# 4-bit feed-forward: sum and difference with the magic number moved from VectorE to GpSimd, with buffers for two turns in flight

## The chip, the core and the metric

The kernel runs on one core of one Trainium2 chip. Its engines are TensorE (PE in the profile, its weight loads PEld), VectorE (DVE), ScalarE (ACT), GpSimd (POOL) and SyncE (SP); each takes its instructions in the order in which they are written, and semaphores join them. The metric is the device time of one execution in microseconds (us). Three runs of the kernel before took 1095.93, 1098.14 and 1101.17 us; the median is 1098.14.

## The reference, cut to what matters

The program is a network of four layers on 2048 tokens of 128 numbers. Each layer normalises its input and adds an attention and a feed-forward part. The change lies in layer 2, whose attention is linear (queries and keys through `elu + 1`) and whose feed-forward part multiplies matrices quantised to 4 bits in blocks of 16:

```python
def fp4_quant_dequant(x):
    xb = x.reshape(shape[:-1] + (shape[-1] // 16, 16))
    scale = jnp.max(jnp.abs(xb), axis=-1, keepdims=True) / 6.0
    scale = jnp.maximum(scale, jnp.float32(1e-12))
    xn = xb / scale
    idx = jnp.searchsorted(_MID, jnp.abs(xn))
    q = _GRID[idx] * jnp.sign(xn) * scale      # grid 0, 0.5, 1, 1.5, 2, 3, 4, 6
    return q.reshape(shape)
...
gate = fp4_linear(x, w_gate)                   # both operands quantised
y = fp4_linear(x, w_up)
h = jax.nn.silu(gate) * y                      # 352 columns a token
return fp4_linear(h, w_down)
```

The kernel rounds to the grid without a search: u is x over its block's scale, the magic number is a power of two taken from the exponent of u (at least 1) times 1.5 x 2^22, and (u + magic) - magic leaves u rounded to the step of the grid. The product with the block's scale gives the result.

## The kernel before, in words

The program runs its phases one after the other, and no engine begins a phase before all have ended the one before. The change lies in `second_phase`, layer 2 as a whole. Its 2048 tokens are 16 tiles of 128 (`NT`); a chunk c is four tiles (512 tokens), a turn g is two tiles (`G = 2`, eight turns).

The phase has three stretches. In the first, VectorE normalises the input, TensorE turns it and projects each chunk to queries, keys and values, ScalarE takes exponentials and ReLUs, and VectorE joins these (`query(c)`, L1649, writes qT; `key_bias(c)`, L1656, writes z; `key(c)`, L1662, writes k). Between them VectorE quantises the same normalised input xn in two halves of 1024 columns: `scale(i)` (L1685 to L1688: block maximum big, its inverse inv), `divide(i)` (L1691 to L1693: u, the mask of its exponent, the magic number), `quantise(i)` (L1696, L1697: the sum and the difference). GpSimd multiplies by the scale (L1618, xq). There is one set of buffers for both halves, so `scale(1)` waits for the first product.

In the second stretch the loop of `average(g)` (L1702 to L1708: den, rden, y) and `move(g)` (L1716) runs attention out turn by turn, between TensorE's `attend`, `turn_y` and `project_y`; `quantise(1)` stands in it behind `average(1)`. TensorE turns xq, and ScalarE takes it to xqT.

The third stretch is the feed-forward loop. For each turn VectorE multiplies two tiles of SiLU and up product to h (L1758, one operand in PSUM), adds finished tiles of earlier turns to x (L1721, one operand in PSUM), and calls `fp4_steps` with no output: nine instructions on 704 columns (L1285 to L1293), each waiting for the one ahead of it (`own.step`). GpSimd waits for the last of them and makes the product hq (L1624). u and big have two buffers, magic and inv one. TensorE turns hq (`turn_h`, L1468), ScalarE copies it, and TensorE projects it down (`project_down`, L1476). The order on TensorE lets the transposes of a turn run two turns behind its gate product:

```python
for i in range(1, NT + 2 * G + 1):
    if i < NT:
        gate_up(i)
    if 2 * G <= i < NT + 2 * G:
        turn_h(i - 2 * G)
    if i > 2 * G:
        project_down(i - 2 * G - 1)
```

`fp4_steps` with an output quantises the weights in the attention phase of layer 1 as well. Phase three, L1775 on, is layer 3; its GpSimd work (L2004 to L2015) and its tensor_scalar of VectorE (L2066) are named below for their durations. The functions that the change touches follow.

## Time and profile before

| what | value |
|---|---|
| median of three runs | 1098.14 us |
| the profiled execution | 1099.57 us |
| its span in the trace | 1097.80 us |
| busy share: TensorE, VectorE, ScalarE, GpSimd | 83%, 75%, 57%, 13% |
| 902.9 to 955.8 us of the span (stretches one and two of phase two) | VectorE busy 44.51 of 52.90 us, TensorE 37.38, GpSimd 9.19 |
| 955.8 to 1014.0 us (feed-forward loop, to the last GpSimd product) | VectorE busy 53.16 of 58.20 us, TensorE 36.99, GpSimd 11.10 |
| 1014.0 to 1019.4 us (last transposes, products, additions) | TensorE busy 5.00 of 5.40 us, VectorE 0.88 |

The times on the left of a timeline row are microseconds from the start of the span. A busy share says how long an engine held instructions, not whether anything waited for it. Names in the rows lose their numbers, so f_u is any of phase two's u buffers; f_ stands for phase two, g_ for phase three.

### The profile page before, as it was taken

To read this page: it belongs to the slowest core of one execution; us is meant where nothing else is said; L and a number is where in the kernel's file an instruction comes from. 1 tells how busy PE (TensorE), PEld (TensorE's weight loads), DVE (VectorE), ACT (ScalarE), POOL (GpSimd) and SP (SyncE) were. 2 spreads that over 40 slices of the span, in tenths; PEclk is the share of its full clock that TensorE was granted. 3 is DMA by queue.
4 is the path that set the end of the run, shared out by engine and by line. 5 is a ranking of instruction groups with operands and counts; after the bars stand their busy time and mean duration, and the time that the engine had idled before them with its cause. 6 is when DMAs were issued, how large, how long until landed. Compare 5 with 4: busy or idle time off the path is not lost. (4 is left out here: it accounts for less than half of the span.)

```text
span 1097.8 us, 22355 instructions
## 1 busy us (share of the span) xinstructions
PE 910.5 (83%) x8663; PEld 478.4 (44%) x8663; DVE 823.3 (75%) x1674; ACT 622.6 (57%) x1318; POOL 137.4 (13%) x146
## 2 busy tenths in 40 slices
PE   5279999999999986975399999999889987765698
PEld 4112222222222215873145554555457765544478
DVE  6599999999999921546488878877825668798587
ACT  4307888888878884434327767767742336232362
POOL 3005500000000061750000000000000002022122
PEclk9658999999999998996659999999988998888699
DMA  4553624214214032752741333333000000000001
GB/s 135 182 99 80 153 72 99 61 40 99 60 41 100 1 80 84 238 171 94 235 108 35 87 82 93 87 83 93 3 1 6 1 1 1 1 0 1 3 6 34
DMA packets 60538, 78.27 MB, mean 71 GB/s; under 512 B 18696, under 2 KB 44065, under 8 KB 60386
## 3 DMA queue, kind: packets, MB, share of 16 engines
q1 hardware_dynamic: 52482, 52.87, 19.3%
q0 software_dynamic: 6896, 23.07, 7.2%
q8 instruction: 69, 1.13, 0.4%
q10 hardware_dynamic: 1056, 0.91, 0.3%
q14 instruction: 35, 0.29, 0.1%
HBM read 51.37 MB, written 17.90 MB: 63 GB/s over the span
## 5 line engine op out<-in xcount | busy, mean ns | idle before, releaser
L792 DVE TENSOR_REDUCE a_negmax<-a_mbank 128x1 f32<-128x1024 f32 (+4 forms) x640 | 487.9, 817 | 77.0 <-PE a_mbank L624 37.4
L756 ACT ACTIVATE a_probs<-a_ebank 128x512 f32<-128x512 f32 (+3 forms) x896 | 434.6, 554 | 182.1 <-PE a_ebank L645 92.8
L617 PE MATMUL a_mbank<-a_moving,a_still 48*128 48x512 bf16 (+4 forms) x1280 | 261.6, 377 | 40.7 <-DMA a_bias_a<-trow 17.6
L645 PE MATMUL a_ebank<-b_moving,b_still 50*128 50x512 bf16 (+4 forms) x1280 | 264.0, 358 | 21.8 <-ACT a_probs L756 19.8
L668 PE MATMUL a_acc<-a_probs,a_slot_v 128*32 128x512 f32 (+3 forms) x1792 | 219.9, 563 | 1.1 <-ACT a_probs L756 1.1
L645 PEld LDWEIGHTS a_ebank<-b_moving,b_still 58*64 58x64 bf16 (+1 forms) x1280 | 84.7, 101 | 251.8 <-ACT a_probs L756 203.9
L617 PEld LDWEIGHTS a_mbank<-a_moving,a_still 56*64 56x64 bf16 (+1 forms) x1280 | 69.4, 103 | 107.5 <-DVE a_negmax L792 64.2
L654 PE MATMUL a_ebank<-a_bias_b,anti 64*64 64x176 bf16 (+4 forms) x1728 | 85.7, 227 | 0.0
L654 PEld LDWEIGHTS a_ebank<-a_bias_b,anti 64*64 64x64 bf16 x1728 | 68.1, 108 | 8.8 <-issue 0.2
L624 PE MATMUL a_mbank<-a_bias_a,anti 64*64 64x176 bf16 (+3 forms) x576 | 65.3, 239 | 0.0
L668 PEld LDWEIGHTS a_acc<-a_probs,a_slot_v 128*32 128x32 f32 x1792 | 35.3, 108 | 51.4 <-issue 39.1
L1614 POOL TENSOR_TENSOR f_xb<-x,b_row 128x512 f32<-128x512 f32 x4 | 4.9, 1258 | 404.1 <-SPq L1308 404.1
L922 POOL DMA_INDIRECT expert<-in_expert_rows,expert_at x23 | 22.4, 973 | 250.0 <-PE a_mbank L617 244.8
L1250 DVE SCALAR_TENSOR_TENSOR x<-m_yp,m_w,x 128x128 f32<-128x128 f32 x128 | 36.0, 344 | 21.3 <-PE m_yp L1176 21.3
L1032 ACT ACTIVATE m_hid<-m_hp,expert 128x128 f32<-128x128 f32 x92 | 26.3, 368 | 39.2 <-PE m_hp L976 39.2
L1208 ACT ACTIVATE m_hid<-m_hp,b 128x512 f32<-128x512 f32 x32 | 22.0, 687 | 46.1 <-PE m_hp L1167 46.1
L1176 PEld LDWEIGHTS m_yp<-w,m_hid 128*128 128x128 f32 x256 | 33.7, 192 | 15.5 <-issue 14.8
L624 PEld LDWEIGHTS a_mbank<-a_bias_a,anti 64*64 64x64 bf16 x576 | 34.6, 114 | 2.5
L1167 PE MATMUL m_hp<-xnT,w 128*128 128x512 f32 x64 | 34.8, 630 | 0.0
L1176 PE MATMUL m_yp<-w,m_hid 128*128 128x128 f32 x256 | 33.9, 275 | 0.0
L1109 POOL DMA_INDIRECT spread_rows<-m_y,m_token x23 | 24.6, 1068 | 32.1 <-DVE m_y L1082 27.5
L976 PE MATMUL m_hp<-m_xT,expert 128*128 128x128 f32 x184 | 26.5, 290 | 1.5 <-issue 1.5
(360 smaller groups left out, 1136.8 us busy)
## 6 DMA issues: line engine op xcount, KB each, us to landing
a_slot_v<-vo SPq DMA_DIRECT2D x16, 512.0 KB, 5.2
stack<-s_parts SPq DMA_DIRECT2D x16, 384.0 KB
b_moving<-stack SPq DMA_DIRECT2D x64, 96.0 KB, 3.3
b_still<-stack SPq DMA_DIRECT2D x32, 192.0 KB, 4.2
a_still<-stack SPq DMA_DIRECT2D x62, 96.0 KB, 2.6
a_moving<-stack SPq DMA_DIRECT2D x62, 96.0 KB, 2.8
stack<-s_parts SPq DMA_DIRECT2D x16, 256.0 KB
a_bias_b<-trow SPq DMA_DIRECT2D x32, 66.0 KB, 4.3
```

The lines of the kernel that those rows point to most:

```text
L617: last = nc.tensor.matmul(mbank[COLS * c:COLS * (c + 1), bank, lo - left:hi - left], S.a_still[rows, pr, at[c]:at[c] + COLS], S.a_moving[r ...
L624: last = nc.tensor.matmul(mbank[COLS * c:COLS * (c + 1), bank, first - left:end - left], turn, bias_a[mine, pr, first + shift:end + shift] ...
L645: last = nc.tensor.matmul(ebank[COLS * c:COLS * (c + 1), s % NE, lo:512], S.b_still[rows, buf, pr, at:at + COLS], S.b_moving[rows, buf, h, ...
L654: last = nc.tensor.matmul(ebank[HALF * c:HALF * (c + 1), s % NE, first:end], turn, bias_b[mine, buf, pr, part, first - at:end - at], start ...
L668: last = nc.tensor.matmul(acc[32 * j:32 * (j + 1), lo:512], slot_v[:, buf, j, kt, :], probs[:, g % 2, j, lo:512], start=kt == 0, stop=g + ...
L756: nc.scalar.activation(probs[:, g % 2, j, lows[g]:512], ebank[:, s % NE, lows[g]:512], ACT.Exp).then_inc(p_full, 1)
L792: nc.vector.tensor_reduce(to[:, at:at + 1], mbank[:, (index - 1) % NM, 0:right - left], AX.X, ALU.max, negate=True).then_inc(m_empty, 1)
L976: last = nc.tensor.matmul(hp[:, b % 2, m * P:(m + 1) * P], hidden_w(b, m), xT[:, b % 2, :], start=True, stop=True)
L1032: last = nc.scalar.activation(hid[:, b % 2, m, :], hp[:, b % 2, m * P:(m + 1) * P], ACT.Relu, bias=bias1(b, m))
L1167: nc.tensor.matmul(hp[:, i % HB, :], w1[:, e, :], S.xnT[:, c * CH:(c + 1) * CH], start=True, stop=True).then_inc(h_full, 1)
L1176: last = nc.tensor.matmul(yp[:, i % 2, t * P:(t + 1) * P], hid[:, i % 2, t * P:(t + 1) * P], w2[:, e, 0, :], start=True, stop=True)
L1250: last = nc.vector.scalar_tensor_tensor(S.x[:, CT * c + t, :], yp[:, i % 2, t * P:(t + 1) * P], w[:, CT * c + t, e:e + 1], S.x[:, CT * c + ...
```

## The change

The sum and the difference with the magic number go from VectorE to GpSimd, in the quantising of h and of the input; VectorE stops at the magic number. The input is quantised with the same function as h (`fp4_scale`), so that `divide` is no longer a step of its own behind `key(0)` and `key(3)` but stands in `scale`. Both halves of the input, and both turns in flight of h, have their own u, magic and big.

```diff
-def fp4_steps(nc, own, src, out, blocks, tmp):
+def fp4_scale(nc, own, src, blocks, tmp):
...
-    own.step(V.tensor_scalar(magic, magic, 1.0, 1.5 * 2.0 ** 22, ALU.max, ALU.mult))
+    return V.tensor_scalar(magic, magic, 1.0, 1.5 * 2.0 ** 22, ALU.max, ALU.mult)
+
+
+def fp4_steps(nc, own, src, out, blocks, tmp):
...
+    own.step(fp4_scale(nc, own, src, blocks, tmp))
     own.step(V.tensor_tensor(u, u, magic, ALU.add))
-    rounded = V.tensor_tensor(u, u, magic, ALU.subtract)
-    if out is None:
-        return rounded
-    own.step(rounded)
-    return V.tensor_tensor(wide(out), wide(u), spread(big), ALU.mult)
+    own.step(V.tensor_tensor(u, u, magic, ALU.subtract))
+    return V.tensor_tensor(fp4_wide(out), fp4_wide(u), tmp["big"][:, 0:blocks].unsqueeze(2).to_broadcast([P, blocks, FP4]),
+                           ALU.mult)
...
+        inv = sb("inv", [P, HALF // FP4])
+        halves = [{"inv": inv, "u": sb(f"xu{i}", [P, HALF]), "magic": sb(f"xmagic{i}", [P, HALF]),
+                   "big": sb(f"xbig{i}", [P, HALF // FP4])} for i in range(2)]
+        turns = [{"inv": inv, "u": sb(f"u{i}", [P, G * F]), "magic": sb(f"magic{i}", [P, G * F]),
+                  "big": sb(f"big{i}", [P, G * F // FP4])} for i in range(2)]
...
+            def round_off(n, tmp):
+                u, magic = tmp["u"][:], tmp["magic"][:]
+                nc.gpsimd.tensor_tensor(u, u, magic, ALU.add).then_inc(raised, 1)
+                pool.wait_ge(raised, n + 1)
+                nc.gpsimd.tensor_tensor(u, u, magic, ALU.subtract).then_inc(rounded, 1)
+                pool.wait_ge(rounded, n + 1)
+
             for i in range(2):
-                pool.wait_ge(xu_ready, i + 1)
...
+                pool.wait_ge(x_scaled, i + 1)
+                round_off(i, halves[i])
...
             for g in range(NG):
-                pool.wait_ge(rounded, g + 1)
+                pool.wait_ge(h_scaled, g + 1)
+                round_off(2 + g, turns[g % 2])
...
             def scale(i):
                 if i == 0:
                     dve.wait_ge(xn_ready, NT)
-                else:
-                    dve.wait_ge(xq_ready, i)
...
+                fp4_scale(nc, own, src(i), HALF // FP4, halves[i]).then_inc(x_scaled, 1)
+                dve.wait_ge(x_scaled, i + 1)
...
-            divide(0)
             query(1)
             key(1)
             key_bias(2)
-            quantise(0)
...
-            divide(1)
             for g in range(NG + 2):
...
-                if g == 1:
-                    quantise(1)
...
-                if g == 0:
-                    dve.wait_ge(xq_ready, 2)
-                fp4_steps(nc, own, h[:, g % 2, :], None, G * F // FP4, turns[g % 2]).then_inc(rounded, 1)
-                dve.wait_ge(rounded, g + 1)
+                fp4_scale(nc, own, h[:, g % 2, :], G * F // FP4, turns[g % 2]).then_inc(h_scaled, 1)
+                dve.wait_ge(h_scaled, g + 1)
```

What stands on VectorE in the first stretch before, from query(0) to query(2) (qT is query, z is key_bias, k is key; f2_ is phase two):

```order
L1649 SCALAR_TENSOR_TENSOR f2_qT<-f2_expo,f2_relu 128x512
L1656 TENSOR_TENSOR f2_z<-f2_lq,b_row 128x512
L1662 SCALAR_TENSOR_TENSOR f2_k<-f2_expo,f2_relu 128x512
L1691 TENSOR_TENSOR f2_u<-xn,f2_inv 128x1024
L1692 TENSOR_SCALAR f2_magic<-f2_u 128x1024
L1693 TENSOR_SCALAR f2_magic<-f2_magic 128x1024
L1649 SCALAR_TENSOR_TENSOR f2_qT<-f2_expo,f2_relu 128x512
L1662 SCALAR_TENSOR_TENSOR f2_k<-f2_expo,f2_relu 128x512
L1656 TENSOR_TENSOR f2_z<-f2_lq,b_row 128x512
L1696 TENSOR_TENSOR f2_u<-f2_u,f2_magic 128x1024
L1697 TENSOR_TENSOR f2_u<-f2_u,f2_magic 128x1024
L1649 SCALAR_TENSOR_TENSOR f2_qT<-f2_expo,f2_relu 128x512
```

and now, from the u of the first half to key(2):

```order
L1283 TENSOR_TENSOR f2_xu0<-xn,f2_inv 128x1024
L1284 TENSOR_SCALAR f2_xmagic0<-f2_xu0 128x1024
L1285 TENSOR_SCALAR f2_xmagic0<-f2_xmagic0 128x1024
L1661 SCALAR_TENSOR_TENSOR f2_qT<-f2_expo,f2_relu 128x512
L1668 TENSOR_TENSOR f2_z<-f2_lq,b_row 128x512
L1674 SCALAR_TENSOR_TENSOR f2_k<-f2_expo,f2_relu 128x512
L1661 SCALAR_TENSOR_TENSOR f2_qT<-f2_expo,f2_relu 128x512
L1674 SCALAR_TENSOR_TENSOR f2_k<-f2_expo,f2_relu 128x512
L1668 TENSOR_TENSOR f2_z<-f2_lq,b_row 128x512
L1661 SCALAR_TENSOR_TENSOR f2_qT<-f2_expo,f2_relu 128x512
L1674 SCALAR_TENSOR_TENSOR f2_k<-f2_expo,f2_relu 128x512
```

The three instructions of `divide(0)` have moved ahead of query(0), and the sum and the difference in front of query(2) are gone from this engine.

On GpSimd, before, from the bias ahead of attention's output (xb) to the third turn of the feed-forward loop:

```order
L1614 TENSOR_TENSOR f2_xb<-x,b_row 128x512 x4
L1618 TENSOR_TENSOR f2_xq<-f2_u,f2_big 128x1024 x2
L1624 TENSOR_TENSOR f2_hq<-f2_u0,f2_big0 128x704
L1624 TENSOR_TENSOR f2_hq<-f2_u1,f2_big1 128x704
L1624 TENSOR_TENSOR f2_hq<-f2_u0,f2_big0 128x704
```

and now, from the first half of the input to the second turn:

```order
L1621 TENSOR_TENSOR f2_xu0<-f2_xu0,f2_xmagic0 128x1024
L1623 TENSOR_TENSOR f2_xu0<-f2_xu0,f2_xmagic0 128x1024
L1629 TENSOR_TENSOR f2_xq<-f2_xu0,f2_xbig0 128x1024
L1621 TENSOR_TENSOR f2_xu1<-f2_xu1,f2_xmagic1 128x1024
L1623 TENSOR_TENSOR f2_xu1<-f2_xu1,f2_xmagic1 128x1024
L1629 TENSOR_TENSOR f2_xq<-f2_xu1,f2_xbig1 128x1024
L1621 TENSOR_TENSOR f2_u0<-f2_u0,f2_magic0 128x704
L1623 TENSOR_TENSOR f2_u0<-f2_u0,f2_magic0 128x704
L1636 TENSOR_TENSOR f2_hq<-f2_u0,f2_big0 128x704
L1621 TENSOR_TENSOR f2_u1<-f2_u1,f2_magic1 128x704
L1623 TENSOR_TENSOR f2_u1<-f2_u1,f2_magic1 128x704
L1636 TENSOR_TENSOR f2_hq<-f2_u1,f2_big1 128x704
```

Each product now has its sum and its difference ahead of it on the same engine, in buffers of its own half or turn.

On VectorE in the feed-forward loop before, from the second h of the first turn to the h of the next:

```order
L1758 TENSOR_TENSOR f2_h<-f2_sil,f2_lq 128x352
L1285 TENSOR_REDUCE f2_big0<-f2_h 128x44
L1286 TENSOR_SCALAR f2_big0<-f2_big0 128x44
L1287 RECIPROCAL f2_inv<-f2_big0 128x44
L1288 TENSOR_SCALAR f2_inv<-f2_inv 128x44
L1289 TENSOR_TENSOR f2_u0<-f2_h,f2_inv 128x704
L1290 TENSOR_SCALAR f2_magic<-f2_u0 128x704
L1291 TENSOR_SCALAR f2_magic<-f2_magic 128x704
L1292 TENSOR_TENSOR f2_u0<-f2_u0,f2_magic 128x704
L1293 TENSOR_TENSOR f2_u0<-f2_u0,f2_magic 128x704
L1758 TENSOR_TENSOR f2_h<-f2_sil,f2_tp 128x352
L1758 TENSOR_TENSOR f2_h<-f2_sil,f2_lq 128x352
```

and now the same turn:

```order
L1750 TENSOR_TENSOR f2_h<-f2_sil,f2_lq 128x352
L1279 TENSOR_REDUCE f2_big0<-f2_h 128x44
L1280 TENSOR_SCALAR f2_big0<-f2_big0 128x44
L1281 RECIPROCAL f2_inv<-f2_big0 128x44
L1282 TENSOR_SCALAR f2_inv<-f2_inv 128x44
L1283 TENSOR_TENSOR f2_u0<-f2_h,f2_inv 128x704
L1284 TENSOR_SCALAR f2_magic0<-f2_u0 128x704
L1285 TENSOR_SCALAR f2_magic0<-f2_magic0 128x704
L1750 TENSOR_TENSOR f2_h<-f2_sil,f2_tp 128x352
L1750 TENSOR_TENSOR f2_h<-f2_sil,f2_lq 128x352
```

The turn ends with the magic number, two instructions earlier, and magic has the turn's number.

## Rows read from the trace of the kernel before

**Rows 1.** Page, part 1: busy time, share of the span, instructions of each engine.

```profile
PE 910.5 (83%) x8663; PEld 478.4 (44%) x8663; DVE 823.3 (75%) x1674; ACT 622.6 (57%) x1318; POOL 137.4 (13%) x146
```

**Rows 2.** VectorE timeline, feed-forward loop: start us, us, engine, line, operation, names, shapes, count.

```profile
964.16 0.52 DVE L1758 TENSOR_TENSOR f_h<-f_sil,f_tp 128x352 f32<-128x352 f32 x1
...
965.14 0.89 DVE L1285 TENSOR_REDUCE f_big<-f_h 128x44 f32<-128x704 f32 x1
...
966.07 0.19 DVE L1286 TENSOR_SCALAR f_big<-f_big 128x44 f32<-128x44 f32 x1
...
966.97 0.89 DVE L1289 TENSOR_TENSOR f_u<-f_h,f_inv 128x704 f32<-128x704 f32 x1
...
969.02 0.89 DVE L1292 TENSOR_TENSOR f_u<-f_u,f_magic 128x704 f32<-128x704 f32 x1
...
970.87 0.52 DVE L1758 TENSOR_TENSOR f_h<-f_sil,f_tp 128x352 f32<-128x352 f32 x1
...
1005.59 0.52 DVE L1758 TENSOR_TENSOR f_h<-f_sil,f_tp 128x352 f32<-128x352 f32 x1
```

**Rows 3.** GpSimd timeline, phases two and three; same columns, in brackets idle and releaser.

```profile
927.71 2.31 POOL L1618 TENSOR_TENSOR f_xq<-f_u,f_big 128x1024 f32<-128x1024 f32 x1 [18.83 <-DVE f_u L1697]
...
942.61 1.93 POOL L1618 TENSOR_TENSOR f_xq<-f_u,f_big 128x1024 f32<-128x1024 f32 x1 [12.59 <-DVE f_u L1697]
...
964.20 1.39 POOL L1624 TENSOR_TENSOR f_hq<-f_u,f_big 128x704 f32<-128x704 f32 x1 [19.65 <-DVE f_u L1293]
...
1012.61 1.39 POOL L1624 TENSOR_TENSOR f_hq<-f_u,f_big 128x704 f32<-128x704 f32 x1 [5.59 <-DVE f_u L1293]
...
1020.37 0.45 POOL L2004 TENSOR_TENSOR g_offset<-row 128x128 f32<-128x128 f32 x1 [6.38 <-POOLq L1308]
...
1039.02 1.27 POOL L2010 TENSOR_TENSOR g_zg<-xn,row 128x512 f32<-128x512 f32 x1 [18.19 <-DVE xn L2041]
...
1040.37 1.33 POOL L2012 TENSOR_TENSOR g_zg<-g_zg,g_offset 128x512 f32<-128x512 f32 x1
```

**Rows 4.** VectorE timeline beside those GpSimd instructions.

```profile
927.55 0.68 DVE L1649 SCALAR_TENSOR_TENSOR f_qT<-f_expo,f_relu 128x512 f32<-128x512 f32 x1
928.15 2.42 DVE L1662 SCALAR_TENSOR_TENSOR f_k<-f_expo,f_relu 128x512 f32<-128x512 f32 x1
...
1039.46 1.11 DVE L2066 TENSOR_SCALAR g_quad_q<-g_qk,aff 128x512 f32<-128x512 f32 x1
...
1041.90 0.54 DVE L2066 TENSOR_SCALAR g_lin_q<-g_qk,aff 128x512 f32<-128x512 f32 x1
```

**Rows 5.** VectorE timeline, from the projections into the loop of average and move.

```profile
918.83 0.69 DVE L1649 SCALAR_TENSOR_TENSOR f_qT<-f_expo,f_relu 128x512 f32<-128x512 f32 x1
...
920.63 1.22 DVE L1691 TENSOR_TENSOR f_u<-xn,f_inv 128x1024 f32<-128x1024 f32 x1
...
923.35 0.69 DVE L1649 SCALAR_TENSOR_TENSOR f_qT<-f_expo,f_relu 128x512 f32<-128x512 f32 x1
...
930.50 0.68 DVE L1656 TENSOR_TENSOR f_z<-f_lq,b_row 128x512 f32<-128x512 f32 x1
...
934.24 0.69 DVE L1649 SCALAR_TENSOR_TENSOR f_qT<-f_expo,f_relu 128x512 f32<-128x512 f32 x1
...
938.77 0.42 DVE L1708 TENSOR_TENSOR f_y<-f_lq,f_rden 128x256 f32<-128x256 f32 x1
...
945.13 0.19 DVE L1702 TENSOR_SCALAR f_den<-f_lq 128x32 f32<-128x32 f32 x1 [1.32 <-PE f_lq L1433]
```

**Rows 6.** TensorE timeline, where it follows VectorE or GpSimd.

```profile
924.69 2.05 PE L1422 MATMUL f_kp<-f_v,f_k 128*128 128x129 f32 x16 [1.42 <-DVE f_k L1662]
...
927.44 1.05 PE L1405 MATMUL f_lq<-wot,xnT 128*128 128x128 f32 x8
...
979.51 0.49 PE L1468 MATMUL f_yv<-ident,f_hq 128*128 128x128 f32 x3
...
982.02 0.83 PE L1476 MATMUL f_po<-f_wd,f_hT 128*128 128x128 f32 x6
```

More of the change, by code:

```diff
@@ L1338, in second_phase @@
         hT = sb("hT", [P, 2, 3, P])
-        tmp = {"u": sb("u", [P, HALF]), "magic": sb("magic", [P, HALF])}
-        tmp.update({n: sb(n, [P, HALF // FP4]) for n in ("inv", "big")})
-        turns = [dict(tmp, u=sb(f"u{i}", [P, G * F]), big=sb(f"big{i}", [P, G * F // FP4])) for i in range(2)]
+        inv = sb("inv", [P, HALF // FP4])
[3 more added lines that the diff above has]
+                  "big": sb(f"big{i}", [P, G * F // FP4])} for i in range(2)]
         bank = lambda n, b: ctx.enter_context(nc.psum_tensor(f"{name}_{n}", [P, b, 512], F32))
@@ L1346, in second_phase @@
         (eps_set, ones_set, var_ready, std_ready, xn_ready, tp_full, tp_empty, q_full, q_expo, q_relu, q_ready, k_full,
-         z_ready, k_expo, k_relu, k_ready, v_full, v_ready, kv_full, kv_taken, state_ready, biased, xu_ready, xq_ready,
+         z_ready, k_expo, k_relu, k_ready, v_full, v_ready, kv_full, kv_taken, state_ready, biased, x_scaled, raised, xq_ready,
          o_full, den_ready, r_ready, y_ready, y_turned, y_copied, product, moved,
-         gu, siluted, h_ready, rounded, hq_ready, h_turned, h_copied, down, added) = (
+         gu, siluted, h_ready, h_scaled, rounded, hq_ready, h_turned, h_copied, down, added) = (
             sem(n) for n in (
@@ L1352, in second_phase @@
                 "q_relu", "q_ready", "k_full", "z_ready", "k_expo", "k_relu", "k_ready", "v_full", "v_ready",
-                "kv_full", "kv_taken", "state_ready", "biased", "xu_ready", "xq_ready", "o_full", "den_ready",
+                "kv_full", "kv_taken", "state_ready", "biased", "x_scaled", "raised", "xq_ready", "o_full", "den_ready",
                 "r_ready", "y_ready", "y_turned", "y_copied", "product", "moved", "gate_up", "silu", "h_ready",
-                "rounded", "hq_ready", "h_turned", "h_copied", "down", "added"))
+                "h_scaled", "rounded", "hq_ready", "h_turned", "h_copied", "down", "added"))
         order = [("w", 0), ("w", 1), ("w", 2)] + [("x", c) for c in range(CHUNKS)] + [("xq", c) for c in range(CHUNKS)]
@@ L1676, in _ @@
             src = lambda i: S.xn[:].rearrange("p t c -> p (t c)")[:, i * HALF:(i + 1) * HALF]
-            u, magic, inv, big = (tmp[n][:] for n in ("u", "magic", "inv", "big"))
-            spread = lambda a: a.unsqueeze(2).to_broadcast([P, a.shape[1], FP4])
             def scale(i):
@@ L1682, in scale @@
                     dve.wait_ge(xn_ready, NT)
-                else:
-                    dve.wait_ge(xq_ready, i)
-                own.step(V.tensor_reduce(big, fp4_wide(src(i)), AX.X, ALU.max, apply_absolute_value=True))
-                own.step(V.tensor_scalar(big, big, 1.0 / 6.0, 1e-12, ALU.mult, ALU.max))
-                own.step(V.reciprocal(inv, big))
-                own.step(V.tensor_scalar(inv, inv, 1.0 - 2.0 ** -22, None, ALU.mult))
-            def divide(i):
-                own.step(V.tensor_tensor(fp4_wide(u), fp4_wide(src(i)), spread(inv), ALU.mult))
-                own.step(V.tensor_scalar(magic.bitcast(I32), u.bitcast(I32), 0x7F800000, None, ALU.bitwise_and))
-                own.step(V.tensor_scalar(magic, magic, 1.0, 1.5 * 2.0 ** 22, ALU.max, ALU.mult))
-            def quantise(i):
-                own.step(V.tensor_tensor(u, u, magic, ALU.add))
-                V.tensor_tensor(u, u, magic, ALU.subtract).then_inc(xu_ready, 1)
+                fp4_scale(nc, own, src(i), HALF // FP4, halves[i]).then_inc(x_scaled, 1)
+                dve.wait_ge(x_scaled, i + 1)
             def average(g):
```

7 lines of the change are left out of this document (5 added, 2 removed).

## The prediction, made before the changed kernel was run

> **What bounds the kernel now.** The page comes first. Over the whole run VectorE is busy 75% and GpSimd 13% [rows 1], but the change touches only phase two, so that stretch is read by itself. In the timeline of VectorE the reader is to see one turn of the feed-forward loop: from the product h at 964.16 to the next at 970.87 its instructions stand one behind the other with some 0.03 us between them, and from 970.87 to 1005.59 five more turns take 34.72 us, 6.94 each [rows 2]. VectorE sets the turn. In each one the sum and the difference with the magic number lie between 969.02 and 970.87, 1.85 us, and that is what leaves this engine. GpSimd's timeline, read next, shows one instruction a turn, 1.39 us, after a long wait for VectorE (19.65 us before the first) [rows 3]. By these two views alone VectorE would give 1.85 us a turn to an engine that idles.
>
> The third view is VectorE beside GpSimd's instructions, and it speaks against that. f_k, a product of two SBUF tensors, takes 2.42 us at 928.15, where its like in the row above, f_qT, takes 0.68: GpSimd's f_xq ran from 927.71 to 930.02, and f_k ended 0.55 us behind it. g_quad_q, a tensor_scalar from SBUF to SBUF, takes 1.11 us at 1039.46 against 0.54 for g_lin_q: GpSimd's g_zg ended at 1040.29, it at 1040.57 [rows 3, 4]. The other way round, f_xq takes 2.31 us where f_qT was running when it began, and 1.93 at 942.61 where nothing of that kind ran. So of these kinds only one runs at a time, each holds its turn to the end, and the next is whoever asked first. Not every VectorE instruction is held: h at 964.16, with one operand in PSUM, is done after 0.52 us and the reduction at 965.14 after 0.89, although f_hq runs from 964.20 to 965.59 [rows 2, 3].
>
> The Trainium skill (SBUF — State Buffer, Who interferes with whom) lists tensor_scalar among the operations that can use the port pair shared with GpSimd, and says that tensor_reduce never contends on trn2. The row of the reduction agrees; whether a tensor_scalar of 44 columns is held no run here shows. By that rule it is held and the change costs 8.4 us, without it 6.8.
>
> **The change part by part.** *GpSimd's new price.* It now does sum, difference and product. The 704-column sum and difference of two full tensors do not occur before. By the slope between g_offset (128 columns, 0.45 us) and g_zg (512, 1.27) a column costs 2.14 ns, so 704 cost 1.27 + 192 x 2.14 ns = 1.68 and 1024 cost 2.37 us [rows 3]. Bounds: at f_hq's price (1.39 for 704, whose second operand repeats in groups of 16) and f_xq's (1.93 for 1024) from below, at g_zg's 2.48 ns a column (1.75 and 2.54) from above. I take 1.65 and 2.32, a little under the slope since f_hq and f_xq lie well under it. Between dependent GpSimd instructions lie 0.08 us (1040.29 to 1040.37). A turn on GpSimd is then 0.08 + 1.65 + 0.08 + 1.65 + 0.08 + 1.39 = 4.93 us. It would fit beside VectorE's remaining 5.1, were it not for the third view.
>
> *Turns of the feed-forward loop.* VectorE's turn begins with what is not held: two h, two additions (PSUM and one SBUF tensor), the reduction. That ends about 2.2 us into the turn, while GpSimd's difference runs (1.81 to 3.46). The small tensor_scalar (0.22 us with its gap, 966.07 on) is held until 3.46 and slips in before the product; the reciprocal runs beside the product; the second small tensor_scalar is held to the product's end at 4.93. After it 0.08 us for that, then u, the mask and the magic number, which took 969.02 - 966.97 = 2.05 us [rows 2]. The new turn is 4.93 + 0.08 + 2.05 = 7.06 us, though VectorE has 1.85 us less to do in it: the three GpSimd instructions and VectorE's held ones stand one behind the other. The six turns from 964.16 to 1005.59 took 41.43 and take 42.36: +0.93. The first turn has no GpSimd work beside it, and gains the whole 1.85. The last one loses: from 1005.59 to the end of its product at 1014.00 it took 8.41 [rows 2, 3], and it takes 7.06 until the magic number is there and 4.93 on GpSimd: +3.58. Behind it TensorE and the last additions follow as before.
>
> *Quantising the input.* Three VectorE instructions (u and the two for the magic number, 920.63 to 923.35, 2.72 us) move ahead of query(0), which stood at 918.83 and now starts at 921.55 [rows 5]. It takes 0.69. GpSimd's sum waits behind it and ends, with its launch hidden, about 2.2 later, at 924.4; key(0) has two SBUF tensors, is held and ends 0.55 behind it. So they alternate: the difference to 927.15, query(1) to 927.7, the product 1.8 more to 929.5, key(1) to 930.05. Before, key(1) released TensorE's f_kp at 924.69, and f_kp, the next projection and its key part ended at 928.49, 3.8 us later [rows 6]. So key_bias(3) starts at 930.1 + 3.8 = 933.9 instead of 930.50: +3.4. That the first sum and difference leave VectorE here buys nothing: it waits for TensorE instead. From key_bias(3) to query(3) it took 3.74 us (930.50 to 934.24), now 2.72 more: query(3) at 940.36. Behind it GpSimd's sum of the second half holds key(3), which ends at 940.36 + 0.69 + 2.2 + 0.55 = 943.8; two small operations later, 0.66 us, the first y starts at 944.5 instead of 938.77: +5.7. The second sum and difference stood after that y, and their leaving buys nothing either: the fourth turn of this loop waits 1.32 us for TensorE at 945.13 [rows 5], whose chain begins with that y. No wait is added on TensorE or ScalarE, the second half is ready on GpSimd at about 947.5, before its transposes are due (as late as everything else), and what was behind y moves by the same 5.7.
>
> *At no cost:* the weights pass the same ten VectorE instructions in the same order. The new buffers replace a wait of VectorE on the first half's product, which had ended at 930.02, before the second half began; that buys nothing. VectorE's new waits on its own last instruction cost about 0.1 us, twice outside the loop.
>
> **The sum.** 5.7 - 1.85 + 0.93 + 3.58 = +8.4 us on the profiled execution's 1099.57 (its span of 1097.80 and 1.77 around it), so 1107.9. That execution lies 1.43 over the median of the runs, 1098.14; on the median it is 1106.5.
>
> One more price is on a page: the Trainium skill (GPSIMD Engine Reference, Elementwise — side-by-side cycle accounting) gives 4497 ns for an addition of 2048 columns, in proportion 1.55 us for 704, an estimate; the rows put it between 1.39 and 1.75. With that price, a turn of 6.86, the sum would be about +6.6.
>
> **The rivals.** *The small tensor_scalars are not held.* Then u is the first that waits. If it came before the difference ends, a turn would be about 6.55; but the addition in front of the reduction waits for TensorE, ScalarE and TensorE behind GpSimd's product, and so u comes after the last product has begun: 4.93, 0.75 (704 columns at f_k's 0.55 for 512), mask and magic number 1.13, gap 0.03: 6.84. Sum 5.7 - 1.85 - 0.4 + 3.4 = +6.8, 1104.9. For it: they are short. Against: tensor_scalar is the kind that was held [rows 4].
>
> *GpSimd is cheap,* 1.39 and 1.93: turn 6.54, the input part 1.2 less for the three that stand on its path. 4.5 - 1.85 - 2.2 + 2.5 = +3.0, 1101.1, no change that can be told. Against: the full tensors of g_zg, at 2.48 ns a column.
>
> *GpSimd wins the tie.* Query(0) and query(3) and GpSimd's sum are released by the same event, VectorE after some 0.03 us, GpSimd after 0.08. Should GpSimd be first, query(3) and key(3) are each held by one instruction: 2.2 more, 1108.7. The price of 2.48 ns a column gives +10.5, about the same.
>
> *The other side: the two engines do not hold each other here,* as two engines with their own queues would not. Then the input part costs nothing and f_k's wait of 1.74 goes. The turn is bound by the longer way round: product done, transposes to down projection 3.34 (979.51 to 982.02 and 0.83 more) [rows 6], the addition and the way through the magic number some 4.1, GpSimd 4.93: 12.4 for two turns, 6.2 each; the first of the six, with no addition, 4.9. Sum -1.7 - 1.85 - 5.5 + 2.7 = -6.3, 1091.8. Between +8.4 with the full waits of [rows 4] and -6.3 with none lie 14.7 us, so in proportion it decides once the waits are under about four tenths of what those rows show. They are against it.
>
> **How the numbers follow.** Chances: forecast 0.45, small ones free 0.22, GpSimd wins the tie or is dear 0.16, GpSimd cheap 0.10, no holding 0.07. Half a per cent, 5.5 us, is about what a measurement of this kernel can tell from no change. The forecast lies 2.9 over that bound, the second 1.3; with the spread of the runs (1095.93 to 1101.17) they give slower with 0.92 and 0.7, the third nearly always: 0.41 + 0.16 + 0.16 = 0.73. Cheap, what is left of the others and a third of the last give 0.22 for no change, the rest of the last 0.05 for faster. The range leaves out the last and the edges: 1100.5 (GpSimd cheap) to 1110.0 (dear, or the tie).
>
> **What would show it.** In the new timeline: u, mask, magic number right behind GpSimd's product in each turn, the turn near 7.06, a small tensor_scalar stretched from 0.19 to some 1 us; GpSimd's three instructions about 4.9 together; key(0), query(1), key(1) and key(3) of some 2.2 to 2.8 us instead of 0.69; y's first start about 5.7 later against the phase's start; an end of the loop about 3.6 later than its last h would give. A turn of 6.2 with held instructions at their old length would make the prediction wrong, and so would a first y no later than before.

## The result, and the profile after

| what | before | after |
|---|---|---|
| median of 15 runs each, us | 1099.67 | 1115.02 |
| lowest to highest | 1094.92 to 1110.63 | 1106.07 to 1125.47 |
| profiled execution, its span | 1099.57, 1097.8 | 1112.89, 1111.1 |
| phase two, from its first to phase three's first VectorE instruction | 116.53 | 129.29 |

After takes 1.0122 of before, 95% interval 1.009 to 1.0154. (The ratio leaves disturbed runs out, the medians do not.) The sign was forecast; the size was not: +8.4 us was worked out, the profiled pair shows 1112.89 - 1099.57 = +13.3, and 1115.02 lies above the range's 1110.0. Phase two accounts for 12.8 of the 13.3; the rest is code that was not changed. From run to run the start of phase two lies between 902 and 909 us, so that below a kernel is read by the length of this phase in its one profiled execution, in five pieces:

| us | start to first y | first y to first h | turns of the loop, h to h | last h to the end of its product | product to phase three |
|---|---|---|---|---|---|
| before | 34.88 | 17.04 | 8.35 6.71 6.78 6.98 6.99 6.98 6.99 | 8.41 | 6.42 |
| after | 42.21 | 17.45 | 6.50 7.05 7.74 7.06 8.38 7.06 7.74 | 11.98 | 6.12 |
| difference | +7.33 | +0.41 | -1.85, then +3.60 | +3.57 | -0.30 |

The first reading is the page's part 1 of the kernel after (busy us, share of the span, instructions), to be held against [rows 1].

```profile
PE 924.8 (83%) x8663; PEld 481.8 (43%) x8663; DVE 821.2 (74%) x1654; ACT 622.7 (56%) x1318; POOL 174.9 (16%) x166
```

VectorE has lost 20 instructions and is busy only 2.1 us less, 821.2 against 823.3; at their old lengths those 20 would have been some 19 us (16 of 0.89 in the loop [rows 2], four of 1.22 in the input). What is left on it has grown longer. TensorE issues the same 8663 instructions and is busy 14.3 us longer, but 8.3 of these lie ahead of phase two (769.23 us before, 777.57 after), in code that was not changed. In phase two it is 6.3 (79.34 and 85.65), and these are what the prediction had no term for.

VectorE's timeline of the kernel after, feed-forward loop (start us, us, engine, line, operation, names, shapes, count; in brackets idle time and releaser):

```profile
971.15 0.52 DVE L1750 TENSOR_TENSOR f_h<-f_sil,f_tp 128x352 f32<-128x352 f32 x1
...
972.14 0.89 DVE L1279 TENSOR_REDUCE f_big<-f_h 128x44 f32<-128x704 f32 x1
973.06 1.60 DVE L1280 TENSOR_SCALAR f_big<-f_big 128x44 f32<-128x44 f32 x1
974.69 0.43 DVE L1281 RECIPROCAL f_inv<-f_big 128x44 f32<-128x44 f32 x1
975.15 0.96 DVE L1282 TENSOR_SCALAR f_inv<-f_inv 128x44 f32<-128x44 f32 x1
...
978.20 0.52 DVE L1750 TENSOR_TENSOR f_h<-f_sil,f_tp 128x352 f32<-128x352 f32 x1
979.91 0.52 DVE L1750 TENSOR_TENSOR f_h<-f_sil,f_lq 128x352 f32<-128x352 f32 x1 [1.19 <-ACT f_sil L1570]
...
980.98 0.88 DVE L1279 TENSOR_REDUCE f_big<-f_h 128x44 f32<-128x704 f32 x1
981.89 1.29 DVE L1280 TENSOR_SCALAR f_big<-f_big 128x44 f32<-128x44 f32 x1
...
985.94 0.52 DVE L1750 TENSOR_TENSOR f_h<-f_sil,f_tp 128x352 f32<-128x352 f32 x1
...
995.99 0.52 DVE L1750 TENSOR_TENSOR f_h<-f_sil,f_lq 128x352 f32<-128x352 f32 x1 [2.27 <-ACT f_sil L1570]
```

GpSimd's timeline beside it, same columns:

```profile
971.19 1.68 POOL L1621 TENSOR_TENSOR f_u<-f_u,f_magic 128x704 f32<-128x704 f32 x1 [20.30 <-DVE f_magic L1285]
972.95 1.66 POOL L1623 TENSOR_TENSOR f_u<-f_u,f_magic 128x704 f32<-128x704 f32 x1
974.69 1.38 POOL L1636 TENSOR_TENSOR f_hq<-f_u,f_big 128x704 f32<-128x704 f32 x1
978.25 1.67 POOL L1621 TENSOR_TENSOR f_u<-f_u,f_magic 128x704 f32<-128x704 f32 x1 [2.17 <-DVE f_magic L1285]
979.99 1.67 POOL L1623 TENSOR_TENSOR f_u<-f_u,f_magic 128x704 f32<-128x704 f32 x1
981.75 1.39 POOL L1636 TENSOR_TENSOR f_hq<-f_u,f_big 128x704 f32<-128x704 f32 x1
```

The turn from 971.15 to 978.20 is the forecast one: 7.05 us. The first small tensor_scalar, 0.19 before [rows 2], takes 1.60 and ends at 974.66, when GpSimd's difference has ended (972.95 + 1.66 = 974.61); the reciprocal runs beside the product; the second small one, again 0.19 by itself, takes 0.96 and ends with the product (976.07). Sum and difference take 1.66 to 1.68 us, where 1.65 had been taken, with 0.08 between.

The next turn, 978.20 to 985.94, takes 7.74. VectorE stands idle for 1.19 us before its second h, for ScalarE's SiLU. So the reduction ends at 981.86, behind GpSimd's difference (981.66), and the small tensor_scalar of 981.89 is held to the end of the product, with nothing left to run beside it. In the turn after next the same wait is 2.27 us. Why SiLU is late stands in TensorE's timeline of the kernel after (same columns; x counts instructions):

```profile
930.42 3.81 PE L1424 MATMUL f_kp<-f_v,f_k 128*128 128x129 f32 x16 [5.21 <-DVE f_k L1674]
934.02 1.82 PE L1402 MATMUL f_lq<-xnT,wot 128*128 128x512 f32 x2
...
976.13 0.90 PE L1470 MATMUL f_yv<-ident,f_hq 128*128 128x128 f32 x3 [2.95 <-POOL f_hq L1636]
976.83 2.56 PE L1460 MATMUL f_lq<-f_wgu,f_xqT 128*128 128x352 f32 x4
...
984.24 1.35 PE L1460 MATMUL f_lq<-f_wgu,f_xqT 128*128 128x352 f32 x4
...
990.93 0.90 PE L1470 MATMUL f_yv<-ident,f_hq 128*128 128x128 f32 x3 [2.96 <-POOL f_hq L1636]
```

The same four instructions of a tile's projection take 1.35 us at 984.24 and 2.56 at 976.83; f_kp takes 3.81, where it took 2.05 [rows 6]. The long ones follow a wait of TensorE, of 2.95 and of 5.21 us, and behind the next such wait, 2.96 us at 990.93, the transposes take 0.90 again. The table by stretch (window, length, busy us of PE, PEld, DVE, ACT, POOL, then PEclk, the granted clock, 1.00 being 2.4 GHz and 0.50 being 1.2 GHz; DMA) shows it, first the kernel after:

```profile
925.20:930.40 5.20, 0.01 (x1) 0.00 (x0) 5.20 (x4) 1.20 (x3) 4.54 (x2) 0.84 0.00 0
930.40:935.60 5.20, 5.18 (x18) 4.28 (x19) 1.86 (x3) 1.15 (x2) 0.00 (x0) 0.50 0.01 3
...
971.70:973.20 1.50, 1.45 (x4) 0.68 (x4) 1.43 (x3) 0.00 (x0) 1.42 (x2) 0.99 0.00 0
973.20:976.10 2.90, 0.00 (x0) 0.00 (x0) 2.83 (x3) 0.46 (x1) 2.80 (x2) 0.50 0.00 0
976.10:979.60 3.50, 3.47 (x9) 2.35 (x10) 2.49 (x5) 1.02 (x3) 1.35 (x1) 0.50 0.00 0
```

and then the kernel before, the wait ahead of key(1)'s product and the work behind it:

```profile
923.20:924.60 1.40, 0.07 (x1) 0.00 (x0) 1.37 (x4) 0.69 (x2) 0.00 (x0) 1.00 0.00 0
924.60:928.50 3.90, 3.81 (x28) 3.33 (x29) 3.87 (x6) 2.01 (x4) 0.79 (x1) 1.00 0.02 4
```

TensorE waits, its clock falls to the lower level, and the work behind the wait runs at half speed until the clock is granted again. The fall has no fixed place in a wait: at 973.2 it comes as the wait of 2.95 us begins, behind 1.45 us of work at 0.99 and another wait, of 2.98; ahead of f_kp it comes within the wait of 5.21 (mean 0.84 over it). The Trainium skill (TensorE: Matmul & The Clock Gate, section HAM oscillation — how this bites in real kernels) describes a loop that falls to the lower level in every pass because each pass waits, there for a transfer; the rows at 976 and 991 agree, with GpSimd's product in the transfer's place. Here it is every second turn and not every one.

In the input stretch the holding shows in VectorE's timeline of the kernel after:

```profile
923.02 2.25 DVE L1674 SCALAR_TENSOR_TENSOR f_k<-f_expo,f_relu 128x512 f32<-128x512 f32 x1
925.20 2.83 DVE L1661 SCALAR_TENSOR_TENSOR f_qT<-f_expo,f_relu 128x512 f32<-128x512 f32 x1
927.95 2.41 DVE L1674 SCALAR_TENSOR_TENSOR f_k<-f_expo,f_relu 128x512 f32<-128x512 f32 x1
...
936.77 0.69 DVE L1668 TENSOR_TENSOR f_z<-f_lq,b_row 128x512 f32<-128x512 f32 x1 [3.89 <-PE f_lq L1407]
...
943.85 2.83 DVE L1674 SCALAR_TENSOR_TENSOR f_k<-f_expo,f_relu 128x512 f32<-128x512 f32 x1
...
947.20 0.42 DVE L1705 TENSOR_TENSOR f_y<-f_lq,f_rden 128x256 f32<-128x256 f32 x1
```

key(0), query(1), key(1) and key(3) take 2.25, 2.83, 2.41 and 2.83 us, where 0.68 or 0.69 is what they take alone, and alternate with GpSimd's f_xu as forecast. Behind key(1), VectorE waits 3.89 us for TensorE at 936.77.

### The profile page after: what moved, and what is told of

The parts are those of the page before. It is cut to its first block and busy times, and to the rows that moved or that the text cites. A ratio compares the mean times of both kernels' runs of the same rounds, so it can differ in the third digit from the quotient of the medians.

```text
span 1111.1 us, 22352 instructions
## 1 busy us (share of the span) xinstructions
PE 924.8 (83%) x8663; PEld 481.8 (43%) x8663; DVE 821.2 (74%) x1654; ACT 622.7 (56%) x1318; POOL 174.9 (16%) x166
## 5 line engine op out<-in xcount | busy, mean ns | idle before, releaser
L645 PE MATMUL a_ebank<-b_moving,b_still 50*128 50x512 bf16 (+4 forms) x1280 | 267.1, 361 | 21.3 <-ACT a_probs L756 18.8
L668 PE MATMUL a_acc<-a_probs,a_slot_v 128*32 128x512 f32 (+3 forms) x1792 | 225.1, 575 | 1.1 <-ACT a_probs L756 1.1
L1032 ACT ACTIVATE m_hid<-m_hp,expert 128x128 f32<-128x128 f32 x92 | 26.2, 368 | 33.2 <-PE m_hp L976 33.2
```

The source lines that it names most:

```text
L645: last = nc.tensor.matmul(ebank[COLS * c:COLS * (c + 1), s % NE, lo:512], S.b_still[rows, buf, pr, at:at + COLS], S.b_moving[rows, buf, h, ...
L668: last = nc.tensor.matmul(acc[32 * j:32 * (j + 1), lo:512], slot_v[:, buf, j, kt, :], probs[:, g % 2, j, lo:512], start=kt == 0, stop=g + ...
L1032: last = nc.scalar.activation(hid[:, b % 2, m, :], hp[:, b % 2, m * P:(m + 1) * P], ACT.Relu, bias=bias1(b, m))
```

## The experiments

Theory A: the two engines hold each other as the prediction says, and besides that TensorE's longer waits drop its clock in two places, behind key(1) and in every second turn. Its rivals put the 4.4 us that are missing from the sum to holding alone: to the small tensor_scalar that misses its place between GpSimd's difference and product, or to a loop that is put out of step by what comes before it. In the expectations A is this theory and the other letters are rivals.

### The two parts alone

The loop alone (before, with round_off on GpSimd in the loop and a magic buffer for each turn):

```diff
-                fp4_steps(nc, own, h[:, g % 2, :], None, G * F // FP4, turns[g % 2]).then_inc(rounded, 1)
+                fp4_scale(nc, own, h[:, g % 2, :], G * F // FP4, turns[g % 2]).then_inc(h_scaled, 1)
```

> Only the feed-forward loop is changed (sum and difference of h on GpSimd, two magic buffers); the input is quantised as before. Theory A (VectorE and GpSimd hold each other, and TensorE, waiting longer for GpSimd's product, falls to its lower clock in every second turn): turns alternate between about 7.06 and 7.7 to 8.4 us, phase two about 5 us longer than before, ratio about 1.0045. Rival B (the excess over the forecast belongs to the input stretch, which delays the loop's buffers): turns of 7.06 throughout, phase two 2.3 us longer, 1.002.

The input alone (after, with sum and difference of h back on VectorE):

```diff
-                round_off(2 + g, turns[g % 2])
...
-                fp4_scale(nc, own, h[:, g % 2, :], G * F // FP4, turns[g % 2]).then_inc(h_scaled, 1)
+                own.step(fp4_scale(nc, own, h[:, g % 2, :], G * F // FP4, turns[g % 2]))
+                u, magic = turns[g % 2]["u"][:], turns[g % 2]["magic"][:]
+                own.step(V.tensor_tensor(u, u, magic, ALU.add))
+                V.tensor_tensor(u, u, magic, ALU.subtract).then_inc(h_rounded, 1)
```

> Only the quantising of the input is changed; the loop keeps sum and difference on VectorE. Theory A: first y some 7.3 us later against the phase's start, loop turns of 6.98 as before, phase two 7.7 us longer, ratio 1.007. With the working of the forecast (no clock): 5.7 us. If the two halves of the change are independent, this and the loop-only kernel add up to the 12.8 us of the whole change.

Measured: the loop alone 1.0028 of before (0.9987 to 1.0069), phase two 119.55, +3.0; the input alone 1.0045 (0.9994 to 1.0095), phase two 123.42, +6.9, first y at 41.95. Neither ratio can be told from 1 by itself; the phases can be compared. Together 9.9 of the whole change's 12.8: 2.9 us belong to neither part alone. Most of them are in the loop, whose six middle turns take 42.37 us alone and 45.03 in after: alone, its turns are 6.50 7.05 7.07 7.07 7.05 7.07 7.06 and never 7.74, against what A expected here. Rows of this kernel say why, from TensorE's timeline and then from VectorE's:

```profile
964.34 1.80 PE L1474 MATMUL f_tp<-f_wgu,f_xqT 128*128 128x352 f32 x4 [2.98 <-DVE f_h L1782]
968.75 0.90 PE L1484 MATMUL f_yv<-ident,f_hq 128*128 128x128 f32 x3 [2.61 <-POOL f_hq L1648]
...
982.88 0.55 PE L1484 MATMUL f_yv<-ident,f_hq 128*128 128x128 f32 x3 [2.47 <-POOL f_hq L1648]
...
983.94 1.35 PE L1474 MATMUL f_lq<-f_wgu,f_xqT 128*128 128x352 f32 x4
```

```profile
972.54 0.52 DVE L1782 TENSOR_TENSOR f_h<-f_sil,f_lq 128x352 f32<-128x352 f32 x1 [1.19 <-ACT f_sil L1584]
...
974.28 0.18 DVE L1308 TENSOR_SCALAR f_big<-f_big 128x44 f32<-128x44 f32 x1
```

In these turns the clock fell once, within the 1.80 us of work behind a wait of 2.98; it stayed low through the next wait, of 2.61, and h waited the same 1.19; but the reduction ended at 974.24, just ahead of GpSimd's difference (974.30), and the small tensor_scalar got the gap of 0.08 us. So the turn was not lengthened, and behind later waits of 2.47 us TensorE ran at full speed. In after, the reduction of the same turn came 0.20 us behind the difference, because the addition in front of it, at 980.77, waited 0.33 us for TensorE's down projection, whose transposes took 0.85 us there and 0.66 here. Two theories have a part in this: the clock makes h late, the missed gap turns that into a long turn.

### TensorE kept busy while it waits

Products of the identity with itself, into columns of a PSUM bank that nobody reads, in front of the waits for GpSimd and VectorE (after, with these lines):

```diff
+            def fill(bank, n):
+                for _ in range(n):
+                    nc.tensor.matmul(bank[:, 0, 3 * P:4 * P], S.ident[:], S.ident[:], start=True, stop=True)
...
-                pe.wait_ge(hq_ready, t // G + 1)
...
+                if t % G == 0:
+                    fill(back[t % 2], 10)
+                pe.wait_ge(hq_ready, t // G + 1)
...
+                    fill(kp, 22)
...
+                    if g == 1:
+                        fill(yv, 28)
```

> The whole change, plus products of the identity with itself on TensorE in its three kinds of long waits (22 before the first key product, 28 before the first transpose of y, 10 before the transposes of each even tile of h), into PSUM columns that nothing reads. Theory A (clock): the lower clock behind these waits goes, turns come back to 7.06, the first y to about 5.6 us later than before, phase two to about 8 us longer than before, 4 to 5 less than the whole change. Rival C (the excess is more holding between VectorE and GpSimd, or TensorE's path is simply longer): turns stay at 7.7 to 8.4 in every second turn or grow by the filler's own time.

The same with the loop's fillers alone, and with the two of the input stretch alone:

> The whole change with fillers on TensorE only before the transposes of each even tile of h. Theory A (the lower clock in the loop makes the longer turns): turns of 7.06 throughout, first y still 42.2 us into the phase, phase two about 126.5 us. Rival E (the loop inherits its alternation from the state in which the input stretch leaves it): turns still alternate between 7.06 and 7.7 to 8.4, phase two about 129.

> The whole change with fillers on TensorE only before the first key product and before the first transpose of y. Theory A: first y at 40.5 us of the phase and the way from there to the first h 15.3 us, as with all fillers; loop turns alternate as in the whole change, phase two about 125.5 us. Rival E: turns of 7.06 throughout, as in the loop-only kernel, phase two about 123.

Measured (all: 1.0059 of before, 1.0017 to 1.0102, an interval that overlaps that of after at its edge; the others were run once each):

| us | start to first y | first y to first h | turns | phase two |
|---|---|---|---|---|
| after | 42.21 | 17.45 | 6.50 7.05 7.74 7.06 8.38 7.06 7.74 | 129.29 |
| all fillers | 40.49 | 15.32 | 6.50 7.06 7.07 7.08 7.07 7.07 7.06 | 122.69 |
| loop's alone | 41.92 | 16.90 | 6.50 7.06 7.07 7.09 7.07 7.08 7.07 | 125.60 |
| input's alone | 40.56 | 15.32 | 6.50 7.06 7.75 7.06 7.74 7.06 7.75 | 125.62 |

The kernel with the loop's fillers, TensorE's timeline and one window:

```profile
978.52 2.39 PE L1486 MATMUL f_yv<-ident 128*128 128x128 f32 x20
981.15 0.55 PE L1472 MATMUL f_yv<-ident,f_hq 128*128 128x128 f32 x3 [0.23 <-POOL f_hq L1642]
...
982.21 1.35 PE L1460 MATMUL f_lq<-f_wgu,f_xqT 128*128 128x352 f32 x4
```

```profile
981.10:984.40 3.30, 3.25 (x23) 2.78 (x24) 3.02 (x7) 1.65 (x4) 1.13 (x1) 1.00 0.00 0
```

With TensorE given 2.39 us of useless work in the wait, the transposes take 0.55 again instead of 0.90, the projection 1.35 instead of 2.56, and all turns are 7.06 to 7.09, though the input part is the slow one. So a loop put out of step by the input is not the cause; the input's fillers leave the alternation where it was. They take 1.65 us off the first y of after (1.36 off that with the loop's alone), which then lies 40.56 - 34.88 = 5.7 behind before, the forecast's own +5.7. The fillers ahead of y's first transposes also cut the stretch from y to h to 15.32, under the 17.04 of before: before, too, ran part of it at the lower level (granted clock 0.50 from 937.0 to 943.0).

### Clock or missed gap

In after and in after with the loop's fillers the two small tensor_scalars are folded into the instruction that makes u (their factor 1/6 goes to the down weights; the floor of 1e-12 under a block's maximum is left out):

```diff
-                fp4_scale(nc, own, h[:, g % 2, :], G * F // FP4, turns[g % 2]).then_inc(h_scaled, 1)
...
+                own.step(V.tensor_reduce(big, fp4_wide(hin), AX.X, ALU.max, apply_absolute_value=True))
+                own.step(V.reciprocal(hinv, big))
+                own.step(V.scalar_tensor_tensor(fp4_wide(u), fp4_wide(hin), 6.0 * (1.0 - 2.0 ** -22),
+                                                hinv.unsqueeze(2).to_broadcast([P, G * F // FP4, FP4]), ALU.mult, ALU.mult))
...
```

> The whole change, but in the loop the two small tensor_scalars are gone: the factors 6 and 1 - 2^-22 go into u (scalar_tensor_tensor), the sixth into the down weights, and the floor of 1e-12 under a block's maximum is left out. Theory A (holding goes by kinds, the small ones are held like the long ones): u is the first that is held, the turn falls from 7.06 to 6.6 to 6.85 and no second one misses its place, so no turn of 7.7 or more even where TensorE is at its lower clock. Rival F (the longer turns come from TensorE's path alone): every second turn still 0.7 to 1.3 us longer.

> The kernel without small tensor_scalars in the loop (floor of 1e-12 left out), with the loop's fillers on TensorE. In the run without fillers turns of 6.43 alternated with 7.42 to 7.81, so the missed place of a small tensor_scalar cannot be what makes a longer turn. Theory A (TensorE's lower clock after a wait of 3 us delays h): with the fillers the long turns fall to 6.4 to 6.9, since behind GpSimd's product of 5.5 us the addition still comes 3.4 us later. Rival F (the way round through TensorE is that long at the higher clock too): they stay at 7.4 or more.

Measured, run once each: without the small ones the turns are 6.06 6.43 7.42 6.45 7.81 6.43 7.68 (phase two 126.93); with fillers as well 6.05 6.44 6.54 6.85 6.84 6.84 6.47 (123.85). A had expected the long turns to go with the small tensor_scalars, and they did not. TensorE's timeline of the first, then of the second:

```profile
988.97 0.58 PE L1470 MATMUL f_yv<-ident,f_hq 128*128 128x128 f32 x3 [3.36 <-POOL f_hq L1636]
...
990.64 2.41 PE L1460 MATMUL f_lq<-f_wgu,f_xqT 128*128 128x352 f32 x4
```

```profile
987.82 0.55 PE L1472 MATMUL f_yv<-ident,f_hq 128*128 128x128 f32 x3 [0.39 <-POOL f_hq L1642]
...
988.88 1.35 PE L1460 MATMUL f_lq<-f_wgu,f_xqT 128*128 128x352 f32 x4
```

A shorter turn on VectorE lets TensorE wait longer, 3.36 us, and the clock falls as it did. With the whole change, only fillers in the loop take the long turns away, with the small tensor_scalars and without them, so the clock is their cause there. The missed gap is one of the ways in which a late h is paid for: the loop alone had the late h without the missed gap, and no long turn. How much of each 7.74 is the one and how much the other was not separated further.

### What the move is worth without the holding

Sum and difference of GpSimd on 16 columns instead of all, so that it still waits and signals but holds nobody for long (the rest of u stays unrounded):

```diff
-                u, magic = tmp["u"][:], tmp["magic"][:]
+                u, magic = tmp["u"][:, 0:FP4], tmp["magic"][:, 0:FP4]
```

> The whole change, but GpSimd's sum and difference run over 16 columns only, so the rest of u stays unrounded (work left out). Theory A (holding): with GpSimd down to about 2 us a turn nothing of VectorE is held behind the reduction, turns fall to 5.1 to 5.2 us, phase two ends 12 to 15 us earlier than before. Rival D (the turn is bound by the longer way round through TensorE and the buffers, not by holding): turns of about 6.2 or more, phase two 5 us or less shorter than before.

Measured: 0.9874 of before (0.9831 to 0.9917), phase two 102.14, first y at 34.69, turns from the fourth on 5.12 to 5.13. GpSimd's timeline of one turn of this kernel, then VectorE's small tensor_scalar in it:

```profile
987.12 0.22 POOL L1621 TENSOR_TENSOR f_u<-f_u,f_magic 128x16 f32<-128x16 f32 x1 [3.14 <-DVE f_magic L1285]
987.42 0.22 POOL L1623 TENSOR_TENSOR f_u<-f_u,f_magic 128x16 f32<-128x16 f32 x1
987.72 1.39 POOL L1636 TENSOR_TENSOR f_hq<-f_u,f_big 128x704 f32<-128x704 f32 x1
```

```profile
989.25 0.19 DVE L1280 TENSOR_SCALAR f_big<-f_big 128x44 f32<-128x44 f32 x1
```

6.98 - 5.13 = 1.85 us a turn is exactly what leaves VectorE. The move's gain exists; GpSimd's 3.3 us of sum and difference take it back. In the input stretch there is hardly a gain to take back (34.69 against 34.88), as the prediction had said of those instructions.

### Half the move, and the waits that before already had

Only the difference goes to GpSimd (the loop alone, without its sum there; the input as before):

```diff
-                nc.gpsimd.tensor_tensor(u, u, magic, ALU.add).then_inc(raised, 1)
-                pool.wait_ge(raised, n + 1)
...
+                V.tensor_tensor(u, u, magic, ALU.add).then_inc(h_scaled, 1)
```

> The input as before; in the loop only the difference goes to GpSimd, the sum stays on VectorE. GpSimd 0.08 + 1.67 + 0.08 + 1.39 = 3.22 us a turn. Theory A (holding): the first small tensor_scalar, due 2.25 us into the turn, is held to 3.22, the second is free; turn 0.98 + 6.0 = 6.97, no gain over 6.98; the first turn gains 0.9 and the last loses 0.9, phase two 116.5, within half a microsecond of before. Rival (what counts is VectorE's sum of work): turns of 6.06, phase two about 111.

The same with the small tensor_scalars folded away as above:

> Difference alone on GpSimd and the two small tensor_scalars gone from the loop (factors moved into u and into the down weights, the floor of 1e-12 under a block's maximum left out); the input as before. Theory A: after the reduction only the reciprocal, which is not held, comes before u; u waits to 3.22 us into the turn, then 0.76, mask, magic number and sum 2.1: turn 6.05 against 6.98, first turn 1.35 shorter, last 0.9 longer: phase two about 110.6 us against 116.5, ratio about 0.995. Rival (holding is by the engine's load, not by kind and place): turn near 6.5, phase two 113 or more.

Before with fillers at four places, ahead of key(1)'s product, of the first y's transposes and of the last two turns' transposes, and the kernel of the line above with them (12 instead of 14 at the last):

```diff
+                fill(back[t % 2], {12: 8, 14: 14}.get(t, 0))
...
+                    fill(kp, 4)
...
+                    if g == 1:
+                        fill(yv, 24)
```

> The kernel before, with fillers on TensorE: 4 before the first key product, 24 before the first transpose of y, 8 and 14 before the last two even tiles' transposes. Theory A (the lower clock costs wherever TensorE has waited long, before the change too): the way from first y to first h falls from 17.0 to about 15.3 us, the loop's tail from 6.4 to about 4.5; phase two about 112.8, ratio 0.997. Rival (the lower clock costs only what the change adds): no gain.

> Difference alone on GpSimd, no small tensor_scalars in the loop (floor of 1e-12 left out), and the fillers. If both hold, the gains add: phase two about 107 us against 116.5, ratio about 0.991. If TensorE's clock and the holding hide each other, not more than the better of the two, 110.

| kernel | phase two, us | turn | of before (95%) |
|---|---|---|---|
| before | 116.53 | 6.98 | |
| difference alone | 117.00 | 6.92 | run once |
| difference alone, small tensor_scalars folded away | 110.24 | 6.02 | 0.9975 (0.9933 to 1.0018) |
| before with fillers | 113.56 | 6.98 | 0.9974 (0.9935 to 1.0012) |
| difference alone, small tensor_scalars folded away, fillers | 108.63 | 6.02 (one 6.98) | 0.9953 (0.9911 to 0.9996) |

VectorE's held instruction in the loop with the difference alone, then in that with the fold as well:

```profile
975.58 1.25 DVE L1308 TENSOR_SCALAR f_big<-f_big 128x44 f32<-128x44 f32 x1
```

```profile
988.44 1.30 DVE L1789 SCALAR_TENSOR_TENSOR f_u<-f_h,f_inv 128x704 f32<-128x704 f32 x1
```

One held instruction, 1.25 us for 0.19, eats nearly all of the 0.9 that the moved difference gives: 6.98 becomes 6.92. With it folded away, u is held instead, by 0.41, and the turn is 6.02 (6.05 had been expected). The fold was not run in before by itself, so how the 6.3 us of phase two divide between it and the move is open. TensorE's last turn of before with fillers:

```profile
1011.75 3.29 PE L1483 MATMUL f_yv<-ident 128*128 128x128 f32 x28
1016.47 0.55 PE L1469 MATMUL f_yv<-ident,f_hq 128*128 128x128 f32 x3 [1.44 <-POOL f_hq L1632]
```

and the same place in before:

```profile
1014.05 0.90 PE L1468 MATMUL f_yv<-ident,f_hq 128*128 128x128 f32 x3 [3.84 <-POOL f_hq L1624]
```

The end of the phase falls from 6.42 to 4.86 us and the stretch from y to h from 17.04 to 15.62. Before had the lower level in its own trace at the end of this very loop: the clock fell in the work behind a wait of 3.26 us (which ended at 1007.07) and stayed at 0.50 through the next, of 3.84. By total time before with fillers cannot be told from before, nor can the fold with the difference; both together take less, by an interval that ends just under 1. Their gains in the phase do not quite add, 7.9 us against 6.3 and 3.0: the turn of 6.98, with the clock low from 963.0 to 969.5, takes 0.96 more than the others.

## Why the prediction was wrong in size

- **The holding** was right, and it is what makes the change slower. Small tensor_scalars are held (1.60, 1.29, 0.96 us), which rules out the rival that let them pass; GpSimd's 1.66 to 1.68 rules out the cheap one and the dear one; turns of 7.05 rule out the one of 6.2. The tie went to VectorE both times: query(0) and query(3) began at 921.81 and 943.24, GpSimd's sums 0.05 and 0.04 us behind them. The Trainium skill (SBUF — State Buffer, section Who interferes with whom) had tensor_scalar among the operations that can contend, and at 44 columns the rows of after now agree. No kernel tests the case of no holding as such: the one on 16 columns comes nearest, with turns of 5.13 where 6.2 had been worked out, but it shortens GpSimd's turn by 2.9 us as well.
- **First turn and last turn** were right: -1.85 as worked out, and 11.98 from the last h to the end of its product, where 7.06 + 4.93 = 11.99 stood.
- **The six turns in the middle: the failed step.** +0.93 was worked out from a turn of 7.06 in all of them; three in after are 7.05 or 7.06, the other three 7.74, 8.38 and 7.74, and the six took 45.03 us, +3.6. The sum carried VectorE and GpSimd through the turn and took for granted that TensorE and ScalarE would deliver h as early as before. But GpSimd's product comes later in the turn than it did, TensorE waits 2.95 us for it, where before its waits were at most 2.35 us from the third turn on; it falls to 1.2 GHz and delivers late. Fillers in the loop restore 7.06.
- **Input: mechanism right, size off.** The alternation of query, key and GpSimd came as described, and key(1) ended at 930.36, 25.4 us into the phase (26.2 had been worked out). That 0.8 is not the change's: in this execution key_bias(0), ahead of all that was moved, already starts 11.21 us into the phase, in those of all other kernels here 11.97 to 12.05, and in the six others with this input stretch key(1) ends at 26.15 to 26.22. The failed term is "+3.8" behind it, taken from before: f_kp, the next projection and its key part took 930.42 to 936.72 = 6.3 us, because TensorE had waited 5.21 us and started them at the lower level. That is +2.5 on one side and -0.8 on the other, and the first y was 7.33 later instead of 5.7. From kernel to kernel this size varies: where the input stretch is that of after, without fillers, the first y lies 41.92 to 43.49 us into the phase, 7.0 to 8.6 later than before. With all fillers f_kp takes 2.05 again and y is 40.49 - 34.88 = 5.6 later.
- **"What was behind y moves by the same 5.7"** missed by 0.4 (the second f_kp took 3.05 us instead of 2.62), within what this stretch varies by in the same kernels (16.90 to 17.70), and the end of the phase gained 0.3.

Summed: 1.6 + 0.4 + 2.7 - 0.3 = 4.4 us, which with 8.4 is phase two's 12.8. The prediction's "No wait is added on TensorE or ScalarE" was wrong for TensorE: its wait for key(1) went from 1.42 to 5.21 us, that for the first y from 5.92 to 7.18. It read the granted clock nowhere, although the kernel before showed its lower level in this phase too (a projection of 2.71 us instead of 1.45 at 964.73 behind a wait of 4.83, transposes of 0.90 instead of 0.55 at its end), and priced TensorE's work at the durations of rows whose waits the change was about to lengthen.

## What to carry to other kernels

An engine's low busy share does not by itself say what it may take over: here an element-wise operation moved to GpSimd stood in line with VectorE's own SBUF work, and even a VectorE instruction of 0.19 us then waited out most of a GpSimd instruction of 1.7. Wherever a change makes TensorE wait longer, price the work behind the wait at both clock levels and look in the trace for waits that were already followed by the lower one. A few products into unused PSUM columns in front of such a wait are a cheap test, and took 3.0 us out of this phase even in the kernel before (0.9974 of its time, an interval that holds 1).
